# Bias products as single rows, and a last stage in halves

**Profile.** One profiled execution on the slowest core, in us unless ns is written; L12 is line 12 of the kernel. 1 busy time (PEld: TensorE's weight loads), 2 busy tenths in 40 slices (PEclk: granted clock), 3 DMA queues, 4 the chain that ended last, 5 costly groups with the idle time before them and its releaser, 6 DMA issues. The chain is left out here.

```text
span 782.6 us, 12173 instructions
## 1 busy us (share of the span) xinstructions
PE 739.5 (94%) x4329; PEld 394.9 (50%) x4329; DVE 617.1 (79%) x1107; ACT 421.2 (54%) x879; POOL 150.3 (19%) x171
## 2 busy tenths in 40 slices
PE   8874898999999999999999999989999999999997
PEld 5431232333333332323232322278759999999986
DVE  4899798899999999999999950047726788888886
ACT  1553273677756766666676789932133333333353
POOL 2555000000000000000000000003314555556520
PEclk9986697999999999999999999999999999999999
DMA  7798331021000000000280000030002112222103
GB/s 211 196 261 253 70 110 41 9 74 42 1 2 1 1 2 1 1 1 1 69 246 2 1 2 1 1 119 0 1 1 80 60 72 84 84 84 84 42 1 108
DMA packets 27152, 47.32 MB, mean 60 GB/s; under 512 B 6112, under 2 KB 23008, under 8 KB 26336
## 3 DMA queue, kind: packets, MB, share of 16 engines
q1 hardware_dynamic: 25184, 43.94, 18.8%
q10 hardware_dynamic: 1920, 2.75, 1.2%
HBM read 38.16 MB, written 8.39 MB: 59 GB/s over the span
## 5 line engine op out<-in xcount | busy, mean ns | idle before, releaser
L640 ACT ACTIVATE probs<-psum 128x512 f32<-128x512 f32 (+3 forms) x640 | 289.0, 544 | 143.6 <-PE psum L751 143.1
L538 DVE TENSOR_REDUCE part_max<-psum 128x1 f32<-128x512 f32 (+3 forms) x560 | 338.2, 669 | 22.4 <-PE psum L728 16.0
L728 PE MATMUL psum<-k_stack,q_stack 96*128 96x512 bf16 (+4 forms) x640 | 196.4, 365 | 14.8 <-DVE psum L522 11.3
L751 PE MATMUL psum<-q_stack,k_stack 98*128 98x512 bf16 (+4 forms) x640 | 179.9, 354 | 1.5 <-DMA q_stack<-shift 1.3
L763 PE MATMUL psum<-probs,v_all 128*17 128x512 f32 (+3 forms) x1280 | 148.2, 535 | 0.0
L728 PEld LDWEIGHTS psum<-k_stack,q_stack 96*128 96x128 bf16 (+1 forms) x640 | 52.8, 99 | 180.4 <-DVE part_max L538 137.2
L751 PEld LDWEIGHTS psum<-q_stack,k_stack 98*128 98x128 bf16 (+1 forms) x640 | 60.3, 99 | 67.9 <-ACT probs L640 27.6
L928 POOL MEMSET eps<- 128x4 f32 x1 | 0.1, 102 | 440.2 <-POOLq L323 440.2
L1541 PE MATMUL psum<-ctx_part,qc_part 128*128 128x402 f32 x384 | 77.2, 350 | 1.8 <-PEq L913 1.8
L1617 PE MATMUL psum<-v_parts,p_part 128*128 128x512 f32 (+3 forms) x416 | 77.3, 342 | 0.0
L1541 PEld LDWEIGHTS psum<-ctx_part,qc_part 128*128 128x128 f32 x384 | 69.6, 189 | 3.3 <-issue 2.6
(11 more groups left out here) (146 smaller groups left out, 678.8 us busy)
## 6 DMA issues: line engine op xcount, KB each, us to landing
mask<-in_mask SPq DMA_DIRECT2D x16, 800.5 KB, 4.3
pieces<-k_stack SPq DMA_DIRECT2D x24, 256.0 KB, 5.2
q_stack<-pieces SPq DMA_DIRECT2D x24, 256.0 KB, 4.2
k_stack<-pieces SPq DMA_DIRECT2D x24, 256.0 KB, 4.6
x_sb<-in_x SPq DMA_DIRECT2D x4, 512.0 KB, 8.7
out<-x_sb SPq DMA_DIRECT2D x8, 256.0 KB, 2.2
q_stack<-in_ctxT SPq DMA_DIRECT2D x1, 1601.0 KB, 10.9
probs<-in_cos ACTq DMA_DIRECT2D x4, 256.0 KB
```

Of the source, the lines that this page charges most:

```text
L538: nc.vector.tensor_reduce(part_max[:, h:h + m, r, c:c + 1], src, axis=AX_X, op=ALU.max).then_inc(m_read, 1)
L640: nc.scalar.activation(probs[:, s % 2, h, col:BLK], s_bank[h][:, col:BLK], ACT.Exp, scale=ATTN_SCALE).then_inc(exp_done, 1)
L728: last = nc.tensor.matmul(out, q_stack[b][0:rows, g * G + h, r * P:(r + 1) * P], k_stack[c][0:rows, g * G + h, 0:keys], start=True, stop=True)
L751: nc.tensor.matmul(s_bank[h][:, col:BLK], k_stack[s // TPB][0:rows, g * G + h, (s % TPB) * P:(s % TPB + 1) * P], q_stack[b][0:rows, g * G ...
```

**Starting point.**

| what | before |
|---|---|
| time, median of 3 runs | 784.51 us (784.47 to 789.25) |
| the profiled execution's own time | 784.44 us |
| its span | 782.6 us |
| TensorE busy | 739.5 us (94%) |
| VectorE busy | 617.1 us (79%) |
| ScalarE busy | 421.2 us (54%) |
| GpSimd busy | 150.3 us (19%) |

**Reference program.**

```python
x = x + _L0_attn_ref(_layernorm(x), ...)
# cross: biases are folded into products of weights
Q = q @ Wq.T + bq
K = k @ Wk.T + bk
V = v @ Wv.T + bv
e = jnp.where(mask == 0, MASK_FILL, jnp.einsum('bsd,btd->bst', Q, K) / jnp.sqrt(d_k))
x = x + jnp.einsum('bst,btd->bsd', softmax(e), V) @ Wo.T + bo
# feed-forward: one maximum over all of xn, and a clip, ahead of the product
xn = (x - mu) * jax.lax.rsqrt(var + LN_EPS) * ln_gamma + ln_beta
beta = jnp.mean(jnp.abs(weight))
w_q = jnp.clip(ste_round(weight / (beta + EPS)), -1.0, 1.0)
gamma = jnp.max(jnp.abs(xn))
xq = jnp.clip(xn * QB / gamma, -QB + EPS, QB - EPS)
x = x + jnp.einsum('bsd,du->bsu', xq, w_q) * (gamma * beta / QB)
```

**Patch.** In the fold, job 0 now makes three products at once, each with a weight of one column, so that each result is one row; they lie at partitions 0, 32 and 64 of one bank. ScalarE copies the three rows to `rows`. Job 1 spreads two of them over 128 partitions by products with a row of ones and turns the third into the two columns of `bias_c`; VectorE copies those. Job 6 is gone. In the last stage the last block is turned in two halves, the last tile's norm is centred and multiplied by gamma ahead of its scale, two steps of it move from GpSimd to VectorE, the order of the products changes, blocks 2 and 3 join the two clipped parts into one, and the sums of units 2 and 4 are scaled by ScalarE and added by GpSimd. Declarations are left out of the diff.

```diff
@@ -906,7 +909,7 @@
...
              ("norm", 0), ("turn", 2), ("job", 3), ("output", 2), ("norm", 1), ("turn", 3), ("job", 4),
-             ("output", 3), ("norm", 2), ("job", 5), ("job", 6), ("query", 0), ("sum", 0), ("value", 0),
+             ("output", 3), ("norm", 2), ("job", 5), ("query", 0), ("sum", 0), ("value", 0),
              ("norm", 3), ("value", 1), ("query", 1), ("value", 2), ("query", 2), ("value", 3), ("query", 3)]
@@ -998,13 +1001,13 @@
...
                                         ALU.subtract).then_inc(ctx_low, 1)
-            dve.wait_ge(w_ready, 1)
-            nc.vector.tensor_copy(row_w[:, :], w_bank[0][:, 0:E + 1]).then_inc(row_done, 1)
             add(0)
             dve.wait_ge(w_ready, 2)
+            nc.vector.tensor_copy(row_w[:, :], w_bank[1][:, 0:E + 1]).then_inc(row_done, 1)
+            nc.vector.tensor_copy(bias_c[:, :], w_bank[1][:, 2 * E - EC:2 * E]).then_inc(bias_copied, 1)
             dve.wait_ge(b_o_loaded, 16)
-            nc.vector.tensor_tensor(row_b[:, :], w_bank[1][:, 0:E], b_o[:, :], ALU.add).then_inc(row_done, 1)
+            nc.vector.tensor_tensor(row_b[:, :], w_bank[0][:, 0:E], b_o[:, :], ALU.add).then_inc(row_done, 1)
             dve.wait_ge(row_done, 1)
@@ -1034,10 +1037,13 @@
...
                 act.wait_ge(w_ready, n + 1)
-                bank = w_bank[n % 2]
-                dst = {2: w_qk[:, 0, :], 3: w_qk[:, 1, :], 4: w_vo[:, 0, :], 5: w_vo[:, 1, :], 6: bias_c[:, :]}[n]
-                last = nc.scalar.activation(dst, bank[:, 0:EC if n == 6 else E], ACT.Copy)
-                last.then_inc(w_copied, 1)
+                if n == 0:
+                    for row, width in enumerate((E + 1, E, E)):
+                        nc.scalar.activation(rows[:, row, 0:width], w_bank[0][32 * row:32 * row + 1, 0:width],
+                                             ACT.Copy).then_inc(rows_copied, 1)
+                elif n >= 2:
+                    dst = {2: w_qk[:, 0, :], 3: w_qk[:, 1, :], 4: w_vo[:, 0, :], 5: w_vo[:, 1, :]}[n]
+                    nc.scalar.activation(dst, w_bank[n % 2][:, 0:E], ACT.Copy).then_inc(w_copied, 1)
@@ -1054,7 +1060,7 @@
...
                 act.wait_ge(n_ready, in_n.index(("query", tb)) * EC + EC)
-                act.wait_ge(w_copied, 5)
+                act.wait_ge(bias_copied, 1)
                 for c in range(EC):
@@ -1073,7 +1079,7 @@
...
             steps = {"turn": turn_attn, "norm": turn_norm, "query": query, "value": value,
-                     "job": lambda n: take(n) if n >= 2 else None,
+                     "job": take,
                      "output": lambda tb: None, "sum": lambda n: None}
@@ -1090,26 +1096,33 @@
...
                 elif n >= 2:
-                    pe.wait_ge(row_done, n - 1)
+                    pe.wait_ge(row_done, 2)
+                    pe.wait_ge(bias_copied, 1)
                 bank, c = w_bank[n % 2], n % 2
...
-                    last = product(bank[:, 0:E + 1], lambda e: b_k[:, e:e + 1].to_broadcast([P, P]),
-                                   lambda e: cw_q[:, e, :], HC)
+                    for e in range(HC):
+                        for row, left, right in ((0, b_k, cw_q[:, e, :]), (32, b_v, cw_o[e]), (64, None, cw_k[:, e, :])):
+                            one = cw_q[:, e, E:E + 1] if left is None else left[:, e:e + 1]
+                            width = E + 1 if row == 0 else E
+                            last = nc.tensor.matmul(bank[row:row + 1, 0:width], one, right,
+                                                    start=e == 0, stop=e == HC - 1)
                 elif n == 1:
-                    last = product(bank[:, 0:E], lambda e: b_v[:, e:e + 1].to_broadcast([P, P]),
-                                   lambda e: cw_o[e], HC)
...
+                    pe.wait_ge(ones_set, 1)
+                    pe.wait_ge(rows_copied, 3)
+                    nc.tensor.matmul(w_bank[1][:, 0:E + 1], ones[0:1, :], rows[:, 0, :], start=True, stop=True)
+                    nc.tensor.matmul(w_bank[0][:, 0:E], ones[0:1, :], rows[:, 1, 0:E], start=True, stop=True)
+                    for c in range(EC):
+                        last = nc.tensor.matmul(w_bank[1][:, 2 * E - EC + c:2 * E - EC + c + 1],
+                                                rows[:, 2, c * P:(c + 1) * P], ones[0:1, 0:1],
+                                                start=True, stop=True)
                 elif n < 4:
...
                                    lambda e: cw_k[:, e, :], HC)
-                elif n < 6:
+                else:
                     last = product(bank[:, 0:E], lambda e: cw_v[:, e, c * P:(c + 1) * P],
                                    lambda e: cw_o[e], HC)
-                else:
...
-                    for c in range(EC):
-                        last = product(bank[:, c:c + 1], lambda e: cw_k[:, e, c * P:(c + 1) * P],
-                                       lambda e: cw_q[:, e, E:E + 1], HC)
                 last.then_inc(w_ready, 1)
@@ -1221,9 +1234,13 @@
...
     v_bank = {4: banks(psum, 6), 5: banks(psum, 7), 6: banks(psum, 5)}
-    x_bank = [[banks(psum, n) for n in pair] for pair in ((0, 1), (2, 3), (4, 5), (6, 7))]
+    x_bank = [[banks(psum, n) for n in pair] for pair in ((0, 1), (2, 3), (4, 5))]
+    half_bank = [banks(psum, n).rearrange("p (c t) -> p c t", c=EC) for n in (7, 6)]
     UNITS = TILES // 2
-    out_bank = [banks(psum, u) for u in range(UNITS)]
+    out_bank = [banks(psum, u) for u in (0, 1, 2, 3, 4, 5, 7, 6)]
+    POOL_ADDS = (2, 4)
+    MERGED = (2, 3)
+    scaled = zeros[:, 0:len(POOL_ADDS) * BLK].rearrange("p (n t) -> p n t", n=len(POOL_ADDS))
     top_row, top_all = banks(psum, 5)[0:1, 0:P], banks(psum, 5)[:, P:P + 1]
@@ -1291,7 +1313,10 @@
...
             for u in range(UNITS):
-                sp.wait_ge(out_added, u + 1)
+                if u in POOL_ADDS:
+                    sp.wait_ge(pool_added, POOL_ADDS.index(u) + 1)
+                else:
+                    sp.wait_ge(out_added, u + 1 - len([v for v in POOL_ADDS if v < u]))
                 sp.dma_start(out[u], x[:, 2 * u:2 * u + 2, :]).then_inc(out_sent, 16)
@@ -1344,12 +1369,20 @@
...
                     finish(i - 1)
-                measure(i)
+                if not last:
+                    measure(i)
...
+            pool.wait_ge(var_ready, 1)
+            nc.gpsimd.tensor_tensor(scale[:, :], vb[:, :], consts[:, 2:3], ALU.pow).then_inc(pool_step, 1)
+            for n, u in enumerate(POOL_ADDS):
+                rows = x[:, 2 * u:2 * u + 2, :].rearrange("p t e -> p (t e)")
+                pool.wait_ge(out_scaled, n + 1)
+                nc.gpsimd.tensor_tensor(rows, rows, scaled[:, n, :], ALU.add).then_inc(pool_added, 1)
@@ -1386,14 +1419,30 @@
...
+            def rest_of_half(n):
+                tb, cols = NB - 1, slice(n * 2 * P, (n + 1) * 2 * P)
+                dve.wait_ge(x3_cut, tb * EC + n + 1)
+                dve.wait_ge(x3_copied, tb * EC + n + 1)
+                nc.vector.tensor_tensor(x3_low[tb][:, :, cols], x3_t[:, tb, :, cols],
+                                        x3_high[:, tb, :, cols].bitcast(F32), ALU.subtract).then_inc(x3_rest, 1)
...
+            def centre_last_rows():
+                i = TILES - 1
+                dve.wait_ge(mv_done, i + 1)
+                nc.vector.tensor_scalar(vb[:, :], mv[:, 1:2], 1.0 + FFN_LN_EPS, LN_EPS * FFN_LN_EPS,
+                                        ALU.mult, ALU.add).then_inc(var_ready, 1)
+                dve.wait_ge(zg_done, i)
+                nc.vector.scalar_tensor_tensor(out=z[:, :], in0=x[:, i, :], scalar=mv[:, 0:1], in1=gamma[:, :],
+                                               op0=ALU.subtract, op1=ALU.mult).then_inc(centred, 1)
...
                 i = TILES - 1
-                dve.wait_ge(z_done, i + 1)
+                dve.wait_ge(pool_step, i * POOL_STEPS + 1)
+                dve.wait_ge(centred, 1)
                 dve.sem_inc(waits_met, 1)
-                nc.vector.tensor_tensor(z[:, :], z[:, :], gamma[:, :], ALU.mult).then_inc(last_row, 1)
+                nc.vector.scalar_tensor_tensor(out=x3[:, i, :], in0=z[:, :], scalar=scale[:, :], in1=beta[:, :],
+                                               op0=ALU.mult, op1=ALU.add).then_inc(last_row, 1)
                 dve.wait_ge(last_row, 1)
-                nc.vector.tensor_tensor(x3[:, i, :], z[:, :], beta[:, :], ALU.add).then_inc(last_row, 1)
-                dve.wait_ge(last_row, 2)
                 nc.vector.tensor_reduce(abs_max[:, i:i + 1], x3[:, i, :], axis=AX_X, op=ALU.max,
@@ -1403,6 +1452,13 @@
...
+            def whole_excess(tb):
+                dve.wait_ge(x3_copied, tb * EC + EC)
+                dve.wait_ge(over_done, tb + 1)
+                nc.vector.scalar_tensor_tensor(out=under[:, tb, :, :], in0=x3_t[:, tb, :, :], scalar=bound[:, 0:1],
+                                               in1=over[:, tb, :, :], op0=ALU.add,
+                                               op1=ALU.min).then_inc(excess_done, 1)
@@ -1458,27 +1514,29 @@
...
```

(94 more changed lines are left out.)

**Forecast.** TensorE with VectorE's chain close beside it bounds the fold; TensorE, then VectorE's sums and the stores, the last stage. 784.5 - 4.8 (fold) - 1.5 (last stage) = 778.2 us, range 775.5 to 781.0.

**Effect.** Faster: a run takes 0.84% less time than it did.

The changed kernel takes 781.53 us (median of 20 runs, 778.0 to 785.58), the kernel before 789.23 us (median of 20 runs, 784.05 to 792.36): the ratio is 0.9916, 95% interval 0.9895 to 0.9937, so 0.84% less, or 6.6 us of 789.2. (The two medians lie 7.7 us apart, 0.98%, which is inside the interval.) Of the three runs that stand beside the page of before, two (784.47 and 784.51 us) lie at the low end of its 20 and the third (789.25 us) lies at their median.

What follows compares the result with a forecast made beforehand.

Steps and rivals of the forecast that it cites:

- The level from which the sum was taken: Whole kernel: the forecast gains were subtracted from 784.5 us as the time before the change.
- Job 6 and the clock behind it: Fold, behind the third norm: dropping 32 one-column products saves 3.5 us; full clock in the first query product saves 1.8 us.
- VectorE caps the gain, since the fourth norm needs its xn: Fold, fourth norm: TensorE arrives 5.3 us sooner, but xn is there at about 562.3, so the fold gains 4.8 us.
- The three row products of job 0 overlap: Fold, first job: three lines mostly overlap, near 3.64 us; without overlap some 10.9 us, and the kernel takes 785.0 us.
- VectorE's chain starts 0.8 us sooner: Fold: with no copy ahead of the first sum and a shorter second job, VectorE's chain starts about 0.8 us sooner.
- The last stage gains 1.5 us: Last stage: last turn about 1.5 us sooner, correction products 1.8 us less; stores and GpSimd's sums leave 1.5 us.

**Why the prediction was right and wrong.**

The main cause of the gain is that job 6, the 32 one-column bias products ahead of the first query product, is gone. From the third norm to the fourth the fold takes 15.04 us in all four traced kernels that run job 6 and 11.04 or 11.05 us in all four that don't: 4.0 us. With job 6 alone taken out of the kernel before, the stretch was the same 11.05 us; with job 6 put back into the changed fold, it was 15.04 us again. The rest is 0.85 us from the row products (fold 70.93 against 71.78 us where TensorE had its full clock of 2.4 GHz at the fold's opening, its first 10 us or so; 1.3 to 1.4 us up to the third norm where both opened with as much time at the low clock of 1.2 GHz) and 0.9 us from the last stage. That makes 5.8 to 6.3 us, inside the measured 0.84% (0.63% to 1.05%, 5.0 to 8.3 us). The fastest five of 20 runs agree: their medians are 784.51 us before and 778.74 us after, 5.8 us.

The times of the runs with a single part of the change do not show this split as clearly as the traces do. With job 6 alone left out the kernel took 0.29% less (0.58% to none), with the row products alone 0.63% less (0.39% to 0.87%). TensorE's clock differs from run to run, and whether the row products also make a full clock more frequent stays open.

- **The level from which the sum was taken: wrong, and this put the time outside the range.** The forecast took 6.3 us off 784.5 us, the median of three runs, although one of the three had taken 789.25 us. Over 20 runs the kernel before has a median of 789.23 us; from there the same sum gives 782.9, and 781.53 was measured. The trace of before was one whose fold opened at the full clock (71.78 us); the same fold took 74.57 us where the clock was low for 6.8 us of its opening. The fold's start moved as well, from 513.3 to 516.5 us in the eight traces. Together that can make up to some 6 us, an estimate from these traces; none of the traces is of a run of the kernel before near its median, so the share of each is not shown. Among 52 further runs of it, only 11 had a mean granted clock of 0.967, the traced run's, or more. The forecast time, 778.2, was 3.3 us too low; of the changed kernel's 20 runs one, 778.0 us at a mean clock of 0.973, came below it.
- **Job 6 and the clock behind it: right.** Forecast were 3.5 us of products and 1.8 us of half clock. In the kernel before the granted clock is 0.57 from 560 to 564 us and the first query product takes 5.38 us; in the changed kernel the clock is 1.00 there and the product takes 3.60.
- **VectorE caps the gain, since the fourth norm needs its xn: right.** Forecast was that TensorE would be 5.3 us sooner at the fourth norm and that this would not be gained whole. The stretch from the third norm is 4.0 us shorter, and TensorE waits 1.10 us at its end for xn.
- **The three row products of job 0 overlap: right.** With only the row products put in and job 6 kept, 48 passes took 3.64 us at the full clock, as 16 passes of one full-width product did before. The Trainium skill, "TensorE: Matmul & The Clock Gate", Part 3, "Measured speedup vs the span model", gives 2.38 times for three products side by side, measured with 32 output partitions and 512 columns each. For the one-row products of 256 or 257 columns here these runs show 3.0 times, counted against that full-width product, and the measurement decides.
- **VectorE's chain starts 0.8 us sooner: right at the full clock,** 10.98 against 11.83 us from the fold's start to its first statistics. At a low opening it is 1.3 to 1.4 us.
- **The last stage gains 1.5 us: too much, 0.9 was measured.** Ahead of the stores the forecast had 3.3 us (1.5 of the last turn and 1.8 of correction products), and the last sum comes 2.85 us sooner after the fold (191.64 against 194.49). The stores give 1.9 of it back: all six late ones stand in order behind GpSimd's first sum and then go out back to back at some 330 GB/s. With the two sums of GpSimd put back on VectorE, in one run, the end came 1.06 us sooner, though the last sum was 0.5 us later; what makes up the other 0.9 us was not taken apart.

So the mechanism of the fold held, the starting level was 4.7 us too low, and the last stage was given 0.6 us too much. That the difference was forecast as 0.80% and measured as 0.84% is closer than its parts: the last stage fell short by 0.6 us, and the row products bring up to 0.6 us more than forecast where the fold opens at the low clock.

**What to carry to other kernels.**

Products with a single output column cost twice here: their own time, and the low clock that they leave to the product behind them; look at the granted clock next to them, and at what the other engine will then cap. Before a time is forecast from one trace, see whether it is typical of the runs: the mean granted clock beside each run helps to tell. Where stores leave in order, one that waits for its data holds back all behind it (here 1.06 us), so a sum that moves to a slower engine is better one whose store comes late in that order than the third; that step was not tested here.

**What was not expected of the hardware.**

The fold opened at the full clock in three of eight traces and at 1.2 GHz for 3.4 or 6.8 us in five. In seven of the eight, two of the three at the full clock among them, the program ahead of the fold is the same and so are TensorE's idle stretches there (0.81 and 1.53 us). Three one-row products, written to partitions 0, 32 and 64 of one bank, together cost as much as one product of full width: 3.64 us each way at the full clock, and 5.59 against 5.60 us where the opening had 6.8 us of low clock.
